# Moving a row norm's small operations from VectorE to GpSimd in a delta-rule and expert kernel, with the decay mask added on TensorE

## What was changed

The mask of the decay is no longer multiplied in by GpSimd: TensorE adds -30000 above the diagonal in the bank, so the exponential gives zeros there, ScalarE writes it straight into half of EM, and GpSimd makes the other half as identity minus it. The norm's arithmetic after the aggregate goes to GpSimd, behind the scaling of ken and ahead of its wait for the gram products; the sums go ahead of the second dot, the gates' sum ahead of the router's shift. On ScalarE the normalised rows x2n come after the fifth squaring. The per-head norm is scaled by the logarithm of the variance on ScalarE in place of a reciprocal.

```diff
@@ prog_tensor, for each half g of E (heads 0:4, 4:8)
-  e.matmul(pk[b][:, :], after, dtE[...], start=True, stop=True).then_inc(filled[b], 1)
+  e.matmul(pk[b][:, :], after, dtE[...], start=True, stop=False)
+  e.matmul(flat(b), identb, masked[:, None].broadcast_to([128, 4, 128]),
+           start=False, stop=True).then_inc(filled[b], 1)
@@ prog_scalar
+  e.mul(l8, l9[:, a % 2, 8:9], 0.5)
+  e.drain()
   e.activation(xr[:, a % 2, 1024:1040].bitcast(F32), l9[:, a % 2, 0:8], AF.Exp, scale=-0.5,
-               bias=up20).then_inc(a_rn, 1)
+               bias=l8).then_inc(a_rn, 1)
...
-  e.activation(dtE[:, 0:4], flat(b), AF.Exp).then_inc(emptied[b], 1)
+  for hp in range(4 if b_ else 0):
+      e.wait_ge(*is_out("GA", b_ - 1, hp))
+  e.activation(EM[:, 0:4, 1], flat(b), AF.Exp).then_inc(emptied[b], 1)
# order before: E 0, OT 1, x2n, E 1, gates (ex, lnu), squaring 5
# order after:  E 0, OT 1, E 1, gates (ex, lnu), squaring 5, x2n
@@ VectorE
 def dve_norm(v, a):
     v.drain()
-    m = mv[:, a % 2]
-    v.bn_aggr(m, s6...)
-    (subtract, add | mul, reciprocal | multiply-add | reduce | multiply-max, a drain after each)
+    v.bn_aggr(mv[:, a % 2], s6.rearrange("p h c -> p (h c)")).then_inc(v_st, 1)
# order before: S, dot 2, R 4, dot 3, shift2, logits, G, norm_sums, R 5, K, QT, nsp, norm, x2 0
# order after:  S, norm_sums, dot 2, R 4, dot 3, G, shift2, logits, norm, R 5, K, QT, nsp, x2 0
@@ GpSimd
+def pool_norm(e, a):
+    m, q = mv[:, a % 2], q9[:, a % 2]
+    e.wait_ge(v_st, a + 1)
+    e.tensor_scalar(dmv, s6[:, :, 1::3], m[:, 0:1], None, ALU.subtract)
+    e.tensor_scalar(q[:, 8:9], m[:, 1:2], 1e-5, None, ALU.add).then_inc(g_nm, 1)
+    e.wait_ge(g_nm, 5 * a + 1)
+    e.tensor_mul(dsq, dmv, dmv)
+    e.tensor_scalar(r2, q[:, 8:9], 1e-24, None, ALU.mult).then_inc(g_nm, 1)
+    e.wait_ge(g_nm, 5 * a + 2)
+    e.tensor_scalar(dsq, dsq, 64.0, None, ALU.mult).then_inc(g_nm, 1)
+    e.wait_ge(g_nm, 5 * a + 3)
+    e.tensor_add(dmv, dsq, s6[:, :, 2::3]).then_inc(g_nm, 1)
+    e.wait_ge(g_nm, 5 * a + 4)
+    e.tensor_add(q[:, 0:8], dmv[:, :, 0], dmv[:, :, 1]).then_inc(g_nm, 1)
+    e.wait_ge(g_nm, 5 * a + 5)
+    e.tensor_scalar(q[:, 0:8], q[:, 0:8], r2, None, ALU.max).then_inc(g_q9, 1)
...
-  e.tensor_tensor(EM, dtE[:, :, None].broadcast_to([128, H, 2, 128]),
-                  mask[:, None].broadcast_to([128, H, 2, 128]), ALU.mult).then_inc(g_em, 1)
+  e.tensor_tensor(EM[:, :, 0], identb[:, None].broadcast_to([128, H, 128]), EM[:, :, 1],
+                  ALU.subtract).then_inc(g_em, 1)
   pool_by_head(e, qe, ...); pool_by_head(e, ken[:, bp], ...)
+  if a + 1 < NCH:
+      pool_norm(e, a + 1)
   (wait for GA 0 to 3, then R1 and kdw)
```

More of the change, by code:

```diff
@@ L31, in host_constants @@
     c["c_ones"] = np.ones((128, 128), dtype=np.float32)
-    c["c_mask"] = np.concatenate([-(i[:, None] < i[None, :]).astype(np.float32),
-                                  (i[:, None] <= i[None, :]).astype(np.float32)], axis=1)
+    c["c_masked"] = np.where(i[:, None] > i[None, :], np.float32(-30000.0), np.float32(0.0))
     c["c_iota"] = np.broadcast_to(i.astype(np.float32)[None, :], (128, 128))
@@ L150, in build_nc @@
         upto, after, ones = take(128), take(128), take(128)
-        mask = take3(2, 128)
+        masked = take(128, BF16)
         wr = take3(4, 1024)
@@ L166, in build_nc @@
         mv = take3(4, 2)
-        r2 = take(1)
+        r2, l8 = take(1), take(1)
         w32, ex = take3(2, 24), take3(2, 24)
@@ L237, in build_nc @@
         d_rc, d_out = sem("d_rc"), sem("d_out")
-        v_set, v_be, v_q9, v_z, v_g, v_dec = (sem("v_set"), sem("v_be"), sem("v_q9"), sem("v_z"),
+        v_set, v_be, v_st, g_nm, g_q9, v_z, v_g, v_dec = (sem("v_set"), sem("v_be"), sem("v_st"), sem("g_nm"), sem("g_q9"), sem("v_z"),
                                               sem("v_g"), sem("v_dec"))
@@ L256, in prog_sync @@
             e.dma_start(up20, dr["c_up20"]).then_inc(d_up, 16)
-            for t, n in ((bias24, "bias24"), (nexpa, "alg"), (upto, "c_upto"), (after, "c_after"), (ones, "c_ones"),
-                         (mask.rearrange("p a i -> p (a i)"), "c_mask"), (br, "brR")):
+            for t, n in ((bias24, "bias24"), (nexpa, "alg"), (upto, "c_upto"), (after, "c_after"), (ones, "c_ones"), (br, "brR")):
                 e.dma_start(t, dr[n]).then_inc(d_c, 16)
@@ L395, in prog_tensor @@
             e.wait_ge(g_set, 1)
-            e.wait_ge(d_id, 32)
+            e.wait_ge(d_id, 48)
             for it in range(-2, NCH + 1):
@@ L413, in prog_tensor @@
                     if b_ == 0:
-                        e.wait_ge(d_c, 16 * 7)
+                        e.wait_ge(d_c, 16 * 6)
                     e.wait_ge(g_dec, b_ + 1)
@@ L460, in prog_tensor @@
                     e.wait_ge(emptied[b], j)
-                    e.matmul(pk[b][:, :], after, dtE[:, 0:4].rearrange("p h i -> p (h i)"),
-                             start=True, stop=True).then_inc(filled[b], 1)
+                    e.matmul(pk[b][:, :], after, dtE[:, 0:4].rearrange("p h i -> p (h i)"), start=True, stop=False)
+                    e.matmul(flat(b), identb, masked[:, None].broadcast_to([128, 4, 128]),
+                             start=False, stop=True).then_inc(filled[b], 1)
                 if okd:
@@ L470, in prog_tensor @@
                     e.wait_ge(emptied[b], j)
-                    e.matmul(pk[b][:, :], after, dtE[:, 4:8].rearrange("p h i -> p (h i)"),
-                             start=True, stop=True).then_inc(filled[b], 1)
+                    e.matmul(pk[b][:, :], after, dtE[:, 4:8].rearrange("p h i -> p (h i)"), start=True, stop=False)
+                    e.matmul(flat(b), identb, masked[:, None].broadcast_to([128, 4, 128]),
+                             start=False, stop=True).then_inc(filled[b], 1)
                 if oka:
@@ L667, in prog_scalar @@
                 if oka:
-                    e.wait_ge(v_q9, a + 1)
+                    e.wait_ge(g_q9, a + 1)
                     e.activation(l9[:, a % 2], q9[:, a % 2], AF.Ln, scale=float(2.0 ** 40))
@@ L712, in prog_scalar @@
                     e.wait_ge(filled[b], j + 1)
-                    e.activation(dtE[:, 4:8], flat(b), AF.Exp).then_inc(emptied[b], 1)
+                    e.activation(EM[:, 4:8, 1], flat(b), AF.Exp).then_inc(emptied[b], 1)
                 if oka:
@@ L720, in prog_scalar @@
                     act_square(e, n, 5)
+                if okr:
+                    e.wait_ge(v_nm2, r + 1)
+                    if r:
+                        e.wait_ge(d_x2n, 16 * r)
+                    e.activation(x2n, x2, AF.Identity, scale=st2[:, r % 2], bias=nm2).then_inc(a_x2n, 1)
                 if oka:
@@ L742, in dve_norm_sums @@
             x = xb[:, a % 2]
+            if a:
+                v.wait_ge(g_q9, a)
             v.wait_ge(d_x[a % 2], 16 * (a // 2 + 1))
@@ L874, in prog_vector @@
                                         ALU.add).then_inc(emptied[b], 1)
+                if a + 1 < NCH:
+                    dve_norm_sums(v, a + 1)
                 if okr:
@@ L880, in prog_vector @@
                     dve_dot(v, r, 3)
-                    dve_shift2(v, r)
-                    dve_logits(v, r)
                 if oka:
@@ L886, in prog_vector @@
                     if a == 0:
-                        v.wait_ge(d_c, 16 * 7)
+                        v.wait_ge(d_c, 16 * 6)
                         v.wait_ge(a_set, 1)
@@ L893, in prog_vector @@
                     v.scalar_tensor_tensor(ex[:, a % 2], w, -1.0, w, ALU.mult, ALU.max).then_inc(v_z, 1)
+                if okr:
+                    dve_shift2(v, r)
+                    dve_logits(v, r)
                 if a + 1 < NCH:
-                    dve_norm_sums(v, a + 1)
+                    dve_norm(v, a + 1)
                 if okn:
@@ L907, in prog_vector @@
                                            ALU.max, ALU.add).then_inc(v_dec, 1)
-                if a + 1 < NCH:
-                    dve_norm(v, a + 1)
                 if okd:
@@ L1066, in pool_w2 @@
                         dr["we2"].rearrange("e r d -> r e d")[r:r + 128, :, c:c + 512]).then_inc(d_w2, 16)
+        def pool_norm(e, a):
+            m, q = mv[:, a % 2], q9[:, a % 2]
+            dmv = dm[:, 0].rearrange("p (h c) -> p h c", c=2)
+            dsq = dm[:, 1].rearrange("p (h c) -> p h c", c=2)
+            e.wait_ge(v_st, a + 1)
[12 more added lines that the diff above has]
+            e.tensor_scalar(q[:, 0:8], q[:, 0:8], r2, None, ALU.max).then_inc(g_q9, 1)
         def pool_x2(e, s):
@@ L1076, in prog_gpsimd @@
             e.dma_start(identb, dr["c_ident"]).then_inc(d_id, 16)
+            e.dma_start(masked, dr["c_masked"]).then_inc(d_id, 16)
             e.dma_start(wg, dr["wgbaT"].rearrange("(k p) c -> p k c", p=128)).then_inc(d_id, 16)
@@ L1079, in prog_gpsimd @@
                 e.dma_start(ww[k], dr["wwT"][k * 128:(k + 1) * 128]).then_inc(d_ww, 16)
-            e.wait_ge(d_c, 16 * 7)
-            e.wait_ge(d_id, 32)
+            pool_norm(e, 0)
```

(9 more changed lines are left out.)

## What the kernel has to compute

```python
x = x + attn(layernorm(x));  x = x + experts(layernorm(x))
# attn: B,T,D = 8,2048,1024 as 8 heads of 128; rows of x normalised per head
rk = xf / max(norm(xf per head), 1e-12);   wk = rk shifted by one row
v = (xf @ W_write.T) * beta;               dec = cumsum(decay) in a chunk
L_mask = exp(where(lower, dec_i - dec_j, -inf))
M = where(strict_lower, (wk*beta) @ wk.T * L_mask, 0)
A = inverse(eye + M)
v_new = A @ v - (A @ (wk*beta*exp(dec))) @ S
o = rk*exp(dec) @ S + (rk @ wk.T * L_mask) @ v_new
S = S*exp(dec_last) + (wk*exp(dec_last - dec)).T @ v_new
x = x + (o * gate) @ W_out.T
# experts: each row goes to one of 4, relu(x @ We1[e] + be1) @ We2[e] + be2
```

## Where the time went without the edit

| what | value |
|---|---|
| three runs | 1276.17 us median (1267.09 to 1283.84) |
| profiled execution, its own time | 1270.97 us |
| its span on the slowest core | 1269.4 us (cores 1235.4 to 1269.4) |
| TensorE, VectorE busy | 1043.7 us (82%), 816.6 us (64%) |
| ScalarE, GpSimd busy | 447.0 us (35%), 544.5 us (43%) |
| TensorE share of the chain that ended last | 50% |
| VectorE share of that chain | 16% |

### Profiler output for the unedited kernel

How to read it: one execution, slowest core, us unless ns; L and a number is a source line. 1 busy time by engine, 2 the same in 40 slices (tenths; PEclk the granted TensorE clock), 3 DMA queues, 4 the chain that set the end, 5 groups by cost and what they waited for, 6 DMA issues and landing times.

```text
span 1269.4 us, 27725 instructions; the slowest of 8 cores (1235.4 to 1269.4 us)
## 1 busy us (share of the span) xinstructions
PE 1043.7 (82%) x7792; PEld 596.5 (47%) x7792; DVE 816.6 (64%) x1929; ACT 447.0 (35%) x893; POOL 544.5 (43%) x481
## 2 busy tenths in 40 slices
PE   2758777777787777774389999899999999989997
PEld 1545555555555555662244344344444445444443
DVE  2787888888888888667324546447364564736556
ACT  2536555656666656563143021020201202021120
POOL 5776766667776677852463011110111110111104
PEclk9879999999999999887699999899899999989999
DMA  9756222122222221515677989869969688995955
GB/s 166 202 71 132 77 76 76 47 71 62 76 76 77 76 69 60 101 51 108 151 204 168 116 102 112 113 84 127 130 86 124 89 125 115 129 134 65 132 108 233
DMA packets 94614, 137.15 MB, mean 108 GB/s; under 512 B 7945, under 2 KB 74313, under 8 KB 94354
## 3 DMA queue, kind: packets, MB, share of 16 engines
q0 software_dynamic: 78064, 94.73, 49.8%
q1 hardware_dynamic: 16418, 40.65, 10.3%
HBM read 181.42 MB, written 26.89 MB: 164 GB/s over the span
## 4 chain that ended last, share of the span: by engine, by line
PE 50%; DVE 16%; DMA 14%; issue 7%; DVEq 5%; ACT 3%; POOL 3%; another core or an unknown queue 1%; ACTq 1%; POOLq 0%
PE bank L596 21%; DMA w<-we 13%; PE bank L623 8%; PE bank L381 6%; DVEq L817 3%; ACT arena L632 3%; PE bank L606 2%; DVE arena L816 2%; POOL w L1059 2%; PE bank L356 2%; DVE arena L758 2%; PE bank L339 2%; PE bank L364 2%; DVE arena L745 2%; PE bank L372 1%
## 5 line engine op out<-in xcount | busy, mean ns | idle before, releaser
L596 PE MATMUL bank<-w,arena 128*128 x1216 | 298.1, 391 | 13.4 <-ACT arena L632 12.2
L623 PE MATMUL bank<-w,arena 128*128 x1216 | 270.2, 379 | 2.1 <-issue 2.1
L948 DVE TENSOR_SCALAR arena<-bank,arena 128x128 bf16<-128x128 bf16 x608 | 130.7, 277 | 219.2 <-PE bank L606 193.3
L738 ACT CAST arena<-bank 128x512 bf16<-128x512 f32 x152 | 89.1, 586 | 484.8 <-PE bank L596 482.8
L958 DVE TENSOR_TENSOR arena<-bank,arena 128x512 f32<-128x512 f32 x304 | 209.8, 692 | 69.3 <-PE bank L623 68.6
L632 ACT CAST arena<-bank 128x512 bf16<-128x512 f32 (+4 forms) x416 | 206.2, 571 | 46.6 <-PE bank L339 43.5
L623 PEld LDWEIGHTS bank<-w,arena 128*128 128x128 bf16 x1216 | 115.7, 98 | 144.3 <-issue 11.7
L596 PEld LDWEIGHTS bank<-w,arena 128*128 128x128 bf16 x1216 | 116.2, 100 | 131.9 <-issue 29.2
L1054 POOL TENSOR_TENSOR arena<-arena 128x1024 bf16<-128x1024 bf16 x80 | 162.4, 2046 | 0.0
L780 DVE TENSOR_TENSOR arena<-bank,arena 128x512 bf16<-128x512 f32 (+1 forms) x192 | 113.6, 607 | 70.3 <-PE bank L356 65.0
L1065 POOL DMA_DIRECT2D w<-we x64 | 47.7, 782 | 216.3 <-PE bank L623 215.0
(11 more groups left out here) (160 smaller groups left out, 1249.3 us busy)
## 6 DMA issues: line engine op xcount, KB each, us to landing
w<-we POOLq DMA_DIRECT2D x128, 512.0 KB, 20.0
arena<-x SPq DMA_DIRECT2D x32, 512.0 KB, 5.8
x_s<-arena SPq DMA_DIRECT2D x16, 512.0 KB, 3.4
xr_s<-arena SPq DMA_DIRECT2D x16, 260.0 KB, 2.1
arena<-xr_s SPq DMA_DIRECT2D x16, 260.0 KB, 2.8
x2n_s<-arena SPq DMA_DIRECT2D x16, 256.0 KB, 2.0
w<-wwT POOLq DMA_DIRECT2D x8, 256.0 KB, 12.6
w<-woT POOLq DMA_DIRECT2D x8, 256.0 KB, 11.6
```

The source lines that it names most:

```text
L596: m = e.matmul(pk[b][:, :], xsT[:, k, s * 128:(s + 1) * 128], w1[k][:, bass.ds(x, 512)], start=(k == 0), stop=(k == KC - 1))
L623: m = e.matmul(pk[b][:, :], h1T[:, s, f], w2[2 * f + half][:, bass.ds(x, 512)], start=(f == 0 and g > 0), stop=(f == 3))
L738: e.copy(h1[:, s % 2], pk[b]).then_inc(emptied[b], 1)
L948: m = v.tensor_scalar(h1T[:, s, f], pkb[b][:, f * 128:(f + 1) * 128], b1c[:, g % 2, f, s:s + 1], 0.0, ALU.add, ALU.max)
```

## Timing with the edit

Change in run time: +0.59%.

The changed kernel took 1272.76 us median (1265.29 to 1366.9, 20 runs) against 1266.53 us (1257.21 to 1334.98, 20 runs) for the kernel before: ratio 1.0059, 95% interval 1.003 to 1.0088. Nothing was gained, and a little was lost. Its profiled execution took 1267.28 us, with a span of 1265.7 us on the slowest core.

What follows compares the result with a forecast made beforehand. The prediction took program-ordered VectorE, the fullest engine in the 16-chunk recurrence, as the bound. It summed 4.1 + 1.1 - 0.5 = 4.7 us a chunk, about 70 us over 15 chunks, took 64, and forecast 1212 us, between 1188 and 1244.

Steps and rivals of the forecast that it cites:

- the norm's arithmetic costs 4.1 us a chunk on the path: Recurrence, VectorE between the aggregate and the first output half's eviction: moving the small operations off gives back about 4 us a chunk.
- TensorE's wait for the second exponential, 1.1 us a turn: Recurrence: the second exponential tile leaves ScalarE ahead of the normalised rows, removing a TensorE wait of 1.1 us a chunk.
- the added work on GpSimd is hidden: Six small steps on GpSimd, perhaps 2 to 3 us, fit in its 5.8 us a chunk wait for the gram products.
- some collisions between VectorE and GpSimd land on other operations: Recurrence: such collisions were the reason to take 64 us of the 70 us gain.
- The sum: Gain per chunk in the recurrence: 4.1 + 1.1 - 0.5 = 4.7 us, the 0.5 for two added TensorE matmuls.
- moving the norm's sums costs nothing: VectorE in the recurrence: putting the norm sums ahead of the third dot is neutral in a program-ordered engine.
- The way to the other side: Normalised rows behind the fifth squaring delay output eviction, VectorE's small operations block elsewhere; near 1262 us; within 2%: 0.10.

## Looking back

### Why the prediction was wrong

It forecast 1212 us, 64 below the 1276.17 of three runs, and the change took 1272.76.

The main cause: the change starts GpSimd's large operations earlier in each turn, 2.8 us ahead of the router's shift on VectorE where they had started 2.2 us behind it, and three small operations of VectorE, on 3 to 24 elements in a partition, wait for them to end. They take 5.16 us a turn in the changed kernel (1.61 + 1.78 + 1.77), all on the chain that ended last. With GpSimd held back by one added wait until they are through, and nothing else altered, they take 0.61 us and the kernel 1213.91 us, a ratio of 0.9586 (0.9525 to 0.9648) to the kernel before. In the kernel before, three other operations were caught in the same way (the gates' on 16 elements at 1.32 us, the norm's two at 1.25 and 1.72, 4.29 together). The change took the last two off VectorE, and the first came free at 0.17; the logits and the gates' maximum were exposed instead.

Point by point:

- That the norm's arithmetic costs 4.1 us a chunk on the path was right in the main. With that move alone in the kernel before, the output's eviction followed the aggregate at once, the turn fell from 34.1 to 30.6 us, 3.5 of the 4.1 and some of that perhaps the clock's, and the time was 0.9609 (0.9532 to 0.9685) of before.
- That TensorE's wait for the second exponential, 1.1 us a turn, would go was right as far as the wait is concerned, and wrong as a gain. This is one half of the step that failed: the same earlier exponential is what releases GpSimd. The new order of ScalarE alone made the kernel before slower, 1.0168 (1.0106 to 1.023), with an operation on three elements at 3.61 us.
- That the added work on GpSimd is hidden was right: in the changed kernel GpSimd still waits 55.2 us in nine turns for the gram products. The prediction asked whether GpSimd has time, and not what its earlier start does to VectorE.
- That some collisions between VectorE and GpSimd land on other operations was foreseen, and priced at 6 us in all. This is the other half of the failed step, a term mis-sized: 4.5 us a turn go when they are taken away and 0.5 more with the clock, in 11 of the 16 turns, 55 us in all, nearly the whole forecast gain of 64. The row that gave it away had been read, one norm operation ending with GpSimd's; it was counted as a gain of the move and not as a rule for whatever would run there next.
- The sum had no term for TensorE's clock. In a longer turn of the changed kernel, 36.4 us against 34.5 to 34.7, the clock falls to the level of 1.2 GHz after TensorE has waited 2.29, 1.75 and 1.37 us, and eight matmuls that the turn waits for take 3.40 us in place of 1.89. So it is partly chance that the kernel with the added wait lands within 2 us of the forecast.
- That moving the norm's sums costs nothing was taken for granted, and named the third dot; the edit puts them ahead of the second. No run takes VectorE's new order apart from the rest.
- The way to the other side named two things together, normalised rows that hold up the output's eviction and small operations blocked elsewhere. The second alone was enough: with GpSimd held back and the rows still behind the squaring, the time was 1213.91 us.

The Trainium skill, "SBUF — State Buffer", section "Who interferes with whom", says that a VectorE instruction with two SBUF inputs contends with a GpSimd instruction that reads SBUF, through a shared port that is an exclusive lock. The traces agree: the gates' sum, with one input in a PSUM bank, takes 0.18 us while GpSimd's operation runs, and the maximum right behind it, with both inputs in SBUF, takes 1.61 us. Of the norm's two, the first is a subtraction with one tensor input and one value per partition; it too took 1.25 us beside GpSimd and 0.24 clear of it, and no run here shows why.

The Trainium skill, "Perfetto Trace Analysis", section "Optimizing Scalar/DVE Operations", warns that moving work between VectorE and GpSimd might not help because they share a port. Here the move did help when the rest stayed in its place, a ratio of 0.9609; ScalarE's new order alone, which came with it in the change, did not, 1.0168.

Left open: the balance against the kernel before. Of the norm's 4.14 us, some 1.6 were its own work and not waiting (an estimate: 4.14 less what the two caught operations lose, 1.25 - 0.24 and 1.72 - 0.18). That work is gone from VectorE and the time of the caught operations rose only from 4.29 to 5.16 us, and yet the turn is 1.0 us longer. VectorE's order changed too, and TensorE now waits 20.9 us in nine turns for ScalarE's copies behind the gates' maximum, against 1.4 before; no run takes these apart.

### What to carry to other kernels

A VectorE operation of a few elements that lasts over a microsecond and ends when a GpSimd operation ends is not slow; it is waiting, and taking it away exposes the next one in its place. Before moving an event that releases a large GpSimd operation, list VectorE's small operations with both inputs in SBUF that stand where it will run, and price each at up to one whole GpSimd operation. If GpSimd has slack ahead of its consumer, hold it back with a wait: here that turned 1.0059 into 0.9586. The norm's move alone, at 0.9609, is as good within the intervals; the rest of the change, with the wait, earned nothing more that can be told from noise.

### What the runs showed of the hardware

- The wait for the other engine is booked as the small operation's own busy time. The same instruction on three elements has a mean of 222 ns with the old order of ScalarE and 1768 ns in the change, with next to no idle time before it (0.7 and 0.8 us in eight and nine of them); the view of waits does not name it.
- Where two scalings run back to back on GpSimd, VectorE gets one operation through between them: the two logit operations, 1.78 and 1.77 us, end with one scaling each. A string of small operations can so pay one GpSimd operation apiece.
- It works the other way round too. GpSimd's identity operation took 2.88 us when it was issued at 301.27 during one of the router's dots, which ended at 302.16, and 2.14 us when it started clear of one.
- What stalls VectorE can lower TensorE's clock: in the changed kernel it is 0.50 from 242 to 244 us, after TensorE had waited 2.29, 1.75 and 1.37 us; with GpSimd held back the waits at the first and the last of these places are 0.86 and 0.18 us in the turn shown, and the clock is 1.00 from 200 to 400 us.
